# The order of the tiles in on-chip memory, and the start of the second pair sum

**Profiler page.** How to read it: one execution, slowest core, us unless ns; L and a number is a source line. 1 busy time by engine, 2 the same in 40 slices (tenths; PEclk the granted TensorE clock), 3 DMA queues, 4 the chain that set the end, 5 groups by cost and what they waited for, 6 DMA issues and landing times.

```text
span 293.6 us, 5038 instructions
## 1 busy us (share of the span) xinstructions
PE 285.9 (97%) x1500; PEld 238.1 (81%) x1500; DVE 246.2 (84%) x690; ACT 200.6 (68%) x464; POOL 45.0 (15%) x79
## 2 busy tenths in 40 slices
PE   8999999999999999999999999999999999999991
PEld 6787788888887888888888889988888798888881
DVE  2799899889989988659999998749998997835795
ACT  2889655688884769478784769568884867724444
POOL 3000004301103060001101151001100334000113
PEclk9999999999999999999999999999999999999999
DMA  7502450461013232722213031542201041330002
GB/s 246 229 0 75 144 188 28 124 227 52 29 37 109 71 101 82 214 107 71 71 36 107 11 132 71 190 167 71 71 36 36 0 143 71 88 126 0 12 26 107
DMA packets 12256, 27.23 MB, mean 93 GB/s; under 512 B 1362, under 2 KB 2132, under 8 KB 12116
## 3 DMA queue, kind: packets, MB, share of 16 engines
q1 hardware_dynamic: 11956, 26.03, 26.6%
q10 hardware_dynamic: 288, 1.05, 1.0%
HBM read 22.88 MB, written 4.19 MB: 92 GB/s over the span
## 4 chain that ended last, share of the span: by engine, by line
PE 92%; DVE 4%; ACT 1%; issue 1%; POOL 1%; POOLq 0%; DVEq 0%
PE bank L379 89%; PE bank L650 2%; PE bank L432 1%; DVE first L1397 1%; DVE xr L1613 0%; DVE xr L1618 0%; ACT hn L988 0%; DVE first L1403 0%; POOL first L1074 0%; DVE xn L1410 0%; POOLq L85 0%; DVE hn L1606 0%; DVE hn L1426 0%; POOL first L1144 0%; ACT z L983 0%
## 5 line engine op out<-in xcount | busy, mean ns | idle before, releaser
L379 PE MATMUL bank<-x_hi,w_hl 128*128 128x512 f32 (+1 forms) x122 | 44.3, 404 | 0.0
L379 PE MATMUL bank<-ec_hi,w_hl 128*128 128x512 f32 (+1 forms) x98 | 35.6, 391 | 0.0
L1125 POOL TENSOR_TENSOR EF<-EF 128x132 f32<-128x132 f32 x12 | 6.5, 541 | 135.4 <-DVE EF L1299 135.4
L379 PEld LDWEIGHTS bank<-x_hi,w_hl 128*128 128x128 f32 x122 | 22.9, 188 | 4.7
L863 ACT ACTIVATE xn<-xn,first 128x128 f32<-128x128 f32 x48 | 19.1, 483 | 7.4 <-DVE first L1417 7.4
L379 PE MATMUL bank<-T_hi,cw_hi 128*128 128x256 f32 (+1 forms) x71 | 24.0, 338 | 0.0
L379 PE MATMUL bank<-x_lo,w_hl 128*128 128x512 f32 (+1 forms) x61 | 23.7, 388 | 0.0
L379 PE MATMUL bank<-ec_hi,cw_hi 128*128 128x512 f32 x56 | 23.1, 412 | 0.0
L379 PE MATMUL bank<-ec_lo,cw_hi 128*128 128x512 f32 x56 | 22.4, 400 | 0.0
L379 PE MATMUL bank<-ec_hi,cw_lo 128*128 128x512 f32 x56 | 22.3, 398 | 0.0
L379 PE MATMUL bank<-T_hi,cw_lo 128*128 128x256 f32 (+1 forms) x71 | 22.1, 311 | 0.0
(11 more groups left out here) (183 smaller groups left out, 833.7 us busy)
## 6 DMA issues: line engine op xcount, KB each, us to landing
adj<-adj_dram SPq DMA_DIRECT2D x16, 512.0 KB, 5.1
x<-xt_dram SPq DMA_DIRECT2D x16, 256.0 KB, 3.2
xn<-xn_dram SPq DMA_DIRECT2D x16, 256.0 KB, 4.9
out_dram<-xn SPq DMA_DIRECT2D x15, 256.0 KB, 2.1
xr<-xt_dram SPq DMA_DIRECT2D x12, 256.0 KB, 3.5
xn<-wcv_dram SPq DMA_DIRECT2D x1, 1024.0 KB, 7.4
xr<-xt_dram ACTq DMA_DIRECT2D x1, 768.0 KB, 6.1
EF<-wsm_dram SPq DMA_DIRECT2D x1, 512.0 KB, 3.2
```

The lines of the kernel that those rows point to most:

```text
L379: return nc.tensor.matmul(out, lhs, rhs, start=start, stop=stop, skip_group_check=True)
L1125: nc.gpsimd.tensor_tensor(next_diff(k), even[:, :, 2:], odd[:, :, 0:HQ - 2], ALU.subtract).then_inc(odd_step, 1)
```

**Old kernel.**

| | before |
|---|---|
| measured time, median of three | 296.3 us |
| span of the profiled execution | 293.6 us |
| TensorE matmul busy | 285.9 us (97%), 1500 instructions |
| VectorE busy | 246.2 us (84%) |
| ScalarE busy | 200.6 us (68%) |
| chain that ended last, TensorE's share | 92% |
| granted clock of TensorE, all 40 slices | 9 (90% or more) |

**Computes.**

```python
h = relu(bn1(conv1d(x, conv1_w)))                   # 1 tap
x_conv = relu(bn2(conv1d(h, conv2_w, pad=8)) + x)   # 17 taps along the nodes
s = x @ w_se.T + b_se
A = exp(-squared_distances(s)) * adj
msg = relu(x @ w_msg.T + b_msg)
x_nmp = einsum('bnm,bmd->bnd', A, msg)
gi = concat([x_conv, x_nmp]) @ w_ih.T + b_ih        # three gates: r, z, n
gh = x @ w_hh.T + b_hh
r, z = sigmoid(gi_r + gh_r), sigmoid(gi_z + gh_z)
n = tanh(gi_n + r * gh_n)
out = layernorm(x + (1 - z) * n + z * x)
```

**Modification.** Seven small tiles (first, vec, bias_rows, S, sq3, sq, sqn) are allocated behind the large ones instead of ahead of U, LR, msg, m_hi, m_lo, ec_hi, ec_lo, z and hn; idn stays ahead of these. In values of four bytes per partition, first has 275, idn 128, vec 12, bias_rows 132, S 64, sq3 24, sq and sqn 8 each. `HQ` is 68, so the second pair sum begins at value 208 of its slot instead of 204; a slot has 816 values. No instruction is added or taken away.

```diff
-        first = sb("first", [P, P + MW + NPAR])
-        w_first, wm, cst = first[:, 0:P], first[:, P:P + MW], first[:, P + MW:]
         idn = sb("idn", [P, P])
-        vec = sb("vec", [P, NVEC])
-        bias_rows = sb("bias_rows", [P, MW])
-        idn4 = bias_rows[:, 0:P]
-
-        S = sb("S", [P, Q, MB, 4, 4])
-        sq3, sq, sqn = sb("sq3", [P, MB * 4, 3]), sb("sq", [P, MB * 4, 1]), sb("sqn", [P, MB * 4, 1])
-
         U = sb("U", [P, 2, MB, 4, 32], F32R)
...
         z, hn = sb("z", [P, 2, CH]), sb("hn", [P, 2, CH])
+
+        first = sb("first", [P, P + MW + NPAR])
+        w_first, wm, cst = first[:, 0:P], first[:, P:P + MW], first[:, P + MW:]
+        vec = sb("vec", [P, NVEC])
+        bias_rows = sb("bias_rows", [P, MW])
+        idn4 = bias_rows[:, 0:P]
+
+        S = sb("S", [P, Q, MB, 4, 4])
+        sq3, sq, sqn = sb("sq3", [P, MB * 4, 3]), sb("sq", [P, MB * 4, 1]), sb("sqn", [P, MB * 4, 1])
...
             if k < 2:
-                at = k * (3 * HQ)
+                at = k * (3 * HQ + 4)
```

**Outcome.** Change in run time: -0.23%.

The kernel after takes 295.62 us against 296.28 us before (medians of 18 runs each); the ratio is 0.9977, 95% interval 0.9970 to 0.9983. That is 0.66 us, or 0.23%, less.

The account below looks back on a forecast made before the run. TensorE was taken to bound the kernel; 0.5 to 0.7 us from about 246 matmuls plus half of at most 0.4 us from the z gather, with 92% on the path, gave about 0.8 us less: 295.5 us, range 294.6 to 296.4.

Parts of the forecast that it names:

- TensorE bounds the kernel, and nanoseconds per matmul reach the end: Whole kernel: TensorE is busy 97% of the span and 92% of the last-ending chain, so nanoseconds per matmul reach the end.
- About 246 matmuls on c, m and the second pair sum gain 2 to 3 ns each, 0.5 to 0.7 us: Recorded 512-column matmuls, 141 of ec, 69 of m, 36 of pair sum 1: 0.5 to 0.7 us, at full 4 ns 1.0.
- A start at a multiple of 64 bytes as the reason: Matmul operands: aligned starts run faster; 128x512 matmuls on aligned x_lo average 392 ns, on misaligned ec_lo 396 ns.
- Part of the 4 ns between matmuls on c and on x is the place in the chunk: 128x512 matmuls: other engines' work beside TensorE explains part of 4 ns; the address's share is 2 to 3 ns.
- The gather on z gains 0.2 us: Gather reading z, 385 ns against 379 for xr: 64 of them give at most 0.4 us, half counted.
- ec, m and z begin 11 values or a few more past a multiple of 64 bytes: Before the change, behind eight small tiles of 651 values: these operands' starts, a few values more with padding.
- The way to a slower kernel: Roughly 177 gate and conv1 matmuls on x slow from 0.230 to 0.237 us, adding about 1.2 us: 297.5 us; slower by over 0.2%: 0.08.

**Why the prediction was right about the time and wrong about the reason.**

**Main cause.** The forecast was 295.5 us and the kernel took 295.62, but the gain does not come from starts at multiples of 64 bytes. By the order and sizes of the tiles, the new order happens to put the convolution's result c and the messages m at the same place modulo 256 bytes as the gate weights, and the four elements added to the start of the second pair sum do that for it. In that place a run of 128x512 matmuls settles at 227 ns from start to start; elsewhere c took 232 to 234. Nine matmuls on c in a row took 2.11 us before and 2.03 after. Moving every tile by 32 bytes, so that no gate operand is at a multiple of 64 any more, kept 2.04 us (295.36 us in all); moving the weights (and T and V with them) by 11968 bytes, which isn't a multiple of 256, with c left where it was, gave 2.10 us and 296.01 us. Why this distance counts is not shown; no run moved the weights alone, but during those nine matmuls TensorE reads only c and the weights.

**TensorE bounds the kernel, and nanoseconds per matmul reach the end: right.** The distances of 441 gate and conv1 matmuls sum to 0.65 us less, and the measured time fell by 0.66 us, from 296.28 to 295.62.

**About 246 matmuls on c, m and the second pair sum gain 2 to 3 ns each, 0.5 to 0.7 us: right in size, and that by luck.** The recorded matmuls on c went from a mean of 233.5 to 230.0 ns between starts (134 of them, 0.47 us), those on the second pair sum from 232.3 to 229.0 (36, 0.12 us), those on m of chunk 2 from 233.5 to 230.4 (36, 0.11 us). By the reason given, the old order with a pad of 32 bytes should have gained about as much on c and m; there c averaged 232.2 ns, and the kernel took 296.07 us, 0.16 us less than the kernel before timed with it and not clear of noise. The count also left out 168 convolution matmuls of the same shape on ec that the change moved too; their distances stayed at 40.80 us (40.79 after). Their operands are four separate rows each and begin at another offset for every tap, so they share no single distance from their weights.

**A start at a multiple of 64 bytes as the reason, with the matmuls on x, which begin there, as the measure of a good one: wrong.** With the small tiles left ahead and 32 bytes of padding, c began at a multiple of 64, 128 bytes from the weights modulo 256, and still took 232 ns each; the kernel took 296.07 us. And x, at a multiple of 64 all along, was not at its best: it lay 64 bytes from the weights. Put at distance 0, eight x matmuls went from 1.84 to 1.82 us, three of conv1 (also on x) from 0.71 to 0.68, and the kernel took 295.13 us. Most of what that brought was on the operands behind x: 0.33 us on c, 0.18 and 0.15 us on the two kinds of pair sums (T and m), 0.02 on the gates' x.

**Part of the 4 ns between matmuls on c and on x is the place in the chunk, where other engines work beside TensorE: wrong.** conv1's three matmuls on x came at 0.237 us each by the rows (0.235 by the trace), which looked like contention. With x moved they come at 0.227 us in the same place, beside the same work. With x left and the other moved tiles put off by 32 bytes, conv1's 36 matmuls averaged 230.2 ns instead of 233.7. What looked like contention was the distance from the weights and the unsettled matmuls after a change of operand.

**The gather on z gains 0.2 us: wrong.** Its group stayed at 385 ns and that of xr at 379, and z's 64 distances from start to start add up to 14.23 us before and 14.22 after. Its weights, msg, move together with z, so the distance between the two did not change. The medians of the z group are 379 before and after, so its higher mean is a few long ones and not the address:

```profile
L379 PE MATMUL bank<-z,msg x64: 377/379/484, 34.8 to 257.5; 128*128 128x256 f32 x64
```

```profile
L379 PE MATMUL bank<-z,msg x64: 377/379/483, 35.4 to 257.6; 128*128 128x256 f32 x64
```

(the z operand's view of the kernel before and after: shortest, median, longest ns). The predicted 295.5 us thus held 0.2 us that does not exist.

**ec, m and z begin 11 values or a few more past a multiple of 64 bytes: imprecise.** With each tile rounded up to a multiple of 32 bytes, it was 8 values.

**The way to a slower kernel, x matmuls going from 230 to 237 ns: did not happen.** x_lo stayed at 392 ns, and the gates' 120 matmuls on x went from 230.0 to 230.2 ns from start to start.

**What to carry to other kernels.**

Where a stream of 128x512 matmuls with changing weights and a moving operand in one piece bounds a kernel, compare the distance from start to start between operands that differ only in address, in long uninterrupted stretches, before taking a mean: 227 against 229 to 234 ns here. Look at the moving operand's start relative to the weights' start, modulo 256 bytes, rather than at its own alignment; the order of allocation or a pad sets it without an instruction. An operand that looks aligned isn't a reference until it has been moved too, and its place also shows in the operands that follow it.

**What the runs showed of the hardware.**

- The distance between starts of the gates' 128x512 matmuls in a settled run depended on the distance between the starts of moving operand and weights, modulo 256 bytes: 0 gave 227 ns (c, T, m, and x once moved), 64 gave 229 to 230 (x), 32, 96, 128 and 192 gave 232 to 234. T_hi and T_lo lie 256 bytes apart modulo 512 and both settled at 227, while 128 did not, so 256 is the period as far as it was tried.
- The Trainium skill, page "TensorE: Matmul & The Clock Gate", section "Step-by-step: what each phase is for", says that loading the next tile's weights takes no read bandwidth of on-chip memory from the running matmul. Here moving the weights, with T and V, changed nine matmuls on c from 2.03 to 2.10 us, so the running stream does depend on where these tiles lie. Whether the load takes read bandwidth is not shown: the records show starts, not reads.
- The Trainium skill, page "SBUF — State Buffer", section "Operand start alignment", gives the element size as the unit a start must keep, and calls that a matter of legality and not of speed. The runs agree: starts at 32 and 48 bytes past a multiple of 64 ran, and speed followed the distance from the weights.
- Behind a gap or a change of operand a run needs several matmuls to settle. With x at distance 0, the first six distances behind the first x matmul of chunk 2 in group 1 were 231, 231, 235, 229, 232 and 231 ns, and 226 or 227 from there on. So short runs don't reach 227 ns. In the kernel before, all 120 distances of the second group repeat in the third within 1 ns, so these irregular ones are not noise.
